# A decoder layer on one core: result columns loaded in a token-major-per-choice order and before the last expert pass, gate and up sums in one PSUM bank, convolution heads in two

## The chip, the cores and the metric

The kernel runs on one core of one Trainium2 chip. The metric is the device time of one execution in microseconds; before the change it is 1064.07 us, the median of three runs (1063.92 to 1064.43). The engines are TensorE (PE; its weight loads are shown as PEld), VectorE (DVE), ScalarE (ACT), GpSimd (POOL) and SyncE (SP, which only issues DMAs here). They run their own instruction streams and wait for each other on semaphores.

## The reference

Sixteen sequences of 128 tokens with 256 channels pass through three blocks, each followed by a residual sum and a layer norm:

```python
x = layernorm(x + attention(x))          # 16 heads of 128, softcap 50, causal, gated by a sigmoid per head
x = layernorm(x + convolution(x, ctx))   # kv = v[:, :, None] * x2[:, None]; y = causal long convolution of kv
                                         # with k per head (length 256) + kv * skip; out = sum_i y * x1
x = layernorm(x + moe(x))

# moe: T = 2048 tokens, D = 256, F = 176, E = 32 experts, TOP_K = 6
scores = softmax(x2d @ wg_router.T); topk_w, topk_idx = top_k(scores, 6); topk_w /= sum(topk_w)
# each expert takes its tokens in order, at most C = 2 * (T * 6 // 32) = 768 of them
ye = (silu(xe @ w_gate) * (xe @ w_up)) @ w_down           # per expert
y  = sum over the 6 choices of ye[choice] * topk_w
sh = silu(x2d @ ws_gate) * (x2d @ ws_up) @ ws_down        # a shared expert, F = 352
moe = y + sh
```

All is float32. Where the kernel needs speed in a large product it splits both factors into a high and a low part and sums three products.

## The kernel before, in words

There are two stages in one program, and all orders are written out by hand.

**Front stage** (to about 760 us). Sequences go in 8 groups of 2. One loop over `n` (END = 180 steps) issues, for every engine, the work of step `n`: attention head `n` (n < 128), the output of head `n - 2`, and head `y = n - 24` of the convolution. The convolution of a head on TensorE writes `y_sum`, a view of the bank `ps_y`; VectorE multiplies that by `cT` into `weighted` (L1209) and reduces it into `outT` (L1236); TensorE may start head `y` when `weighted_ready` has reached `y`, which is when head `y - 1` has been read. From step 130 on, when attention is over, the shared expert is worked in units (`gate_up` and `down`) which the table `units_at` places between the heads. Unit `u` of `gate_up` writes the gate sums into `gate_bank[u % 2]` and the up sums into `up_bank[u % 2]`, four banks in all (`ps_qv`, `ps_s`; `ps_k`, `ps_oT`). Routing follows per group on VectorE: the six choices sorted by expert number (choice 0 is the smallest), places in the queues, and per chosen token a row with 256 channels, a weight and a number, which POOL scatters to `queues`. The number says to which row of `results` the expert's output goes: token-major, `(b * 128 + p) * 6 + k`. Last, `finish_plan` writes `plan`, a small table for extra passes (experts with more than 512 tokens).

**Expert stage** (to about 1002 us). Blocks of 256 rows, two per expert, 62 in a written-out loop, then a pass that is a loop over `extra + 1` rounds of two blocks: extra blocks first, and in the last round blocks 62 and 63 of expert 31. SP loads rows when the blocks ahead have freed a buffer, and weights when the splits into high and low are done. TensorE, ScalarE and VectorE do a block in about 3.7 us. ScalarE writes the block's output into one of three `out` buffers, POOL scatters it in two DMAs of 128 rows (L1671), and VectorE copies the numbers of block `n` (L1727) once the scatters of block `n - 3` have landed. In these inputs there is no extra pass: 64 blocks are loaded and scattered.

**Combination.** The six results of every token are summed onto `base` (input and shared expert). After the loop SP issues, for k = 0 to 4, the column `results_in[:, :, k, :]` of 2 MB into `slots[k]` (L1494), each once the blocks it may depend on have been scattered (choice k of six sorted ones can't be an expert above 26 + k), and column 5 in four parts (L1498) when the last pass has landed. VectorE adds columns 0, 1 and 2 onto `base` (L1777). TensorE adds columns 3, 4 and 5 into eight PSUM banks by matmuls with the identity as weights (L1596, L1599), bank `c` holding sequences 2c and 2c + 1. Per pair VectorE then adds the bank to `base` (L1803), takes statistics (L1808) and means (L1814), and, for the pair before, the reciprocal and shift (L1795, L1796); ScalarE takes the root (L1664) and normalises (L1658), SP stores.

## Time and profile before

| | |
|---|---|
| median of three runs | 1064.07 us |
| profiled execution, device time | 1061.5 us |
| its span, first to last instruction | 1059.8 us |
| PE busy | 978.4 us, 92% |
| DVE busy | 706.6 us, 67% |
| ACT busy | 607.4 us, 57% |
| POOL busy | 574.3 us, 54% |
| DMA moved | 172.72 MB, mean 163 GB/s |
| a column load, issue to landing | 17.5 us |
| a scatter of 128 result rows, issue to landing | 3.8 us |
| a load of a block's rows, issue to landing | 3.0 us |

Times count from the first instruction of one profiled execution. Busy is the time in which an engine worked on an instruction; a DMA's issue isn't counted. "PEclk" is the clock that TensorE was granted, as a share of 2.4 GHz: 1.00 or 0.50, and means between these over a stretch. A matmul in plain float32 is recorded as two instructions, so x4 in a row of identity matmuls is two matmuls. A row ends, in brackets, with how long the engine stood idle before it and what released it. Expert-stage names begin with ex_, the front stage's with fr_, the shared expert's with sh_.

### The profile page before, as it was taken

The numbers are of one execution on the slowest core, as the hardware profiler recorded it, in microseconds if no ns is written. First come the engines' busy times: TensorE is split into PE (matmuls) and PEld (weight loads), VectorE is DVE, ScalarE is ACT, GpSimd is POOL, SyncE is SP. The second block draws the span as 40 slices with busy tenths as digits, with TensorE's granted clock in tenths as the row PEclk, the third lists the DMA queues.
The fourth block names the chain that finished last, engine by engine and source line by source line (L and its number), as shares of the span: only waits on it lengthen the run. The fifth ranks groups of instructions, "written<-read, shape, count | busy, mean of one in ns | idle before, by whom it ended". The sixth has DMA issues, their size and how long they took to land.

```text
span 1059.8 us, 22125 instructions
## 1 busy us (share of the span) xinstructions
PE 978.4 (92%) x7234; PEld 913.8 (86%) x7234; DVE 706.6 (67%) x1919; ACT 607.4 (57%) x1529; POOL 574.3 (54%) x694
## 2 busy tenths in 40 slices
PE   5899999999999999999999997877999999999635
PEld 4899899999999999999999997666799999999612
DVE  3444345556856856856856857777688888888655
ACT  3555644555554554554554554214399999999603
POOL 1233444444566566566566576653467777777600
PEclk9999999999999999999999999999999999999957
DMA  5778655555466543232232137425467667675792
GB/s 170 210 215 235 186 175 170 162 180 179 155 200 206 172 121 99 61 101 95 66 101 90 61 102 244 119 69 171 133 192 218 201 201 220 200 213 175 220 347 83
DMA packets 160546, 172.72 MB, mean 163 GB/s; under 512 B 13894, under 2 KB 147885, under 8 KB 160305
## 3 DMA queue, kind: packets, MB, share of 16 engines
q1 hardware_dynamic: 149680, 146.00, 47.1%
q0 software_dynamic: 10752, 25.29, 6.4%
q8 instruction: 61, 1.00, 0.4%
q14 instruction: 53, 0.43, 0.1%
HBM read 100.42 MB, written 77.11 MB: 168 GB/s over the span
## 4 chain that ended last, share of the span: by engine, by line
PE 70%; issue 7%; DMA 6%; POOL 5%; DVE 5%; ACT 4%; SPq 1%; POOLq 0%; ACTq 0%; DVEq 0%
PE fr_ps_qv L53 5%; PE fr_ps_s L654 4%; PE fr_ps_qv L54 4%; PE fr_ps_qv L55 4%; PE fr_ps_o L644 4%; PE fr_ps_y L628 4%; PE ex_ps_gate L1529 2%; PE ex_ps_gate L1524 2%; PE ex_ps_gate L1525 2%; PE ex_ps_rowsT L1513 2%; PE fr_ps_acc L53 2%; PE fr_ps_acc L55 2%; PE fr_ps_acc L54 2%; POOL queues L841 2%; PE fr_ps_k L53 2%
## 5 line engine op out<-in xcount | busy, mean ns | idle before, releaser
L851 POOL TENSOR_TENSOR fr_probs<-fr_probs,fr_causal 128x256 f32<-128x256 f32 x128 | 99.8, 780 | 294.9 <-ACT fr_probs L787 294.9
L1671 POOL DMA_INDIRECT results<-ex_out,ex_number x128 | 137.1, 1071 | 57.6 <-DVE ex_number L1727 35.4
L783 ACT ACTIVATE fr_capped<-fr_ps_s 128x256 f32<-128x256 f32 x128 | 49.2, 385 | 201.7 <-PE fr_ps_s L654 201.7
L1199 DVE TENSOR_TENSOR fr_oT_lo<-fr_ps_oT,fr_oT_hi 128x256 fp32r<-128x256 f32 x128 | 54.1, 423 | 116.2 <-ACT fr_oT_hi L777 115.7
L841 POOL DMA_INDIRECT queues<-fr_rows,fr_place_i x96 | 97.4, 1015 | 38.4 <-DVE fr_rows L1113 20.8
L858 POOL TENSOR_TENSOR fr_wo_lo<-fr_wo_raw,fr_wo_hi 128x256 fp32r<-128x256 f32 x128 | 98.4, 769 | 4.0 <-ACT fr_wo_hi L792 4.0
L833 POOL TENSOR_TENSOR fr_pairs<-fr_vT,fr_cT 128x256 f32<-128x256 f32 x128 | 81.8, 639 | 20.0 <-PE fr_ps_y L629 16.6
L628 PE MATMUL fr_ps_y<-fr_pairs,fr_toeplitz 128*128 128x256 f32 x256 | 77.3, 384 | 10.5 <-DVE fr_weighted L1209 9.7
L53 PE MATMUL fr_ps_acc<-fr_wo_hi,fr_oT_hi 128*128 128x256 f32 x256 | 82.6, 323 | 2.5 <-issue 2.4
L53 PE MATMUL fr_ps_k<-fr_xT_hi,at_w_hi 128*128 128x256 f32 x256 | 82.7, 323 | 0.0
L1209 DVE TENSOR_TENSOR fr_weighted<-fr_ps_y,fr_cT 128x256 f32<-128x256 f32 x128 | 53.9, 421 | 42.0 <-PE fr_ps_y L629 41.7
L654 PE MATMUL fr_ps_s<-fr_qT,fr_kT 128*128 128x128 f32 x512 | 79.0, 277 | 2.6 <-issue 1.5
L53 PE MATMUL fr_ps_qv<-fr_xT_hi,at_w_hi 128*128 128x256 f32 x256 | 79.5, 311 | 0.0
L644 PE MATMUL fr_ps_o<-fr_v,fr_probs 128*128 128x130 f32 x512 | 78.5, 276 | 0.3 <-POOL fr_probs L851 0.3
L644 PEld LDWEIGHTS fr_ps_o<-fr_v,fr_probs 128*128 128x128 f32 x512 | 72.6, 192 | 6.0 <-POOL fr_probs L851 0.5
L904 DVE COPY fr_v<-fr_ps_qv 128x512 f32<-128x512 f32 x63 | 43.5, 691 | 49.0 <-PE fr_ps_qv L55 48.3
L774 ACT ACTIVATE fr_qT<-fr_ps_qv 128x256 f32<-128x256 f32 x128 | 48.7, 381 | 41.4 <-PE fr_ps_qv L55 37.3
L55 PE MATMUL fr_ps_acc<-fr_wo_hi,fr_oT_lo 128*128 128x256 f32 x256 | 72.3, 282 | 0.0
L54 PE MATMUL fr_ps_qv<-fr_xT_lo,at_w_hi 128*128 128x256 f32 x256 | 72.3, 282 | 0.0
L54 PE MATMUL fr_ps_acc<-fr_wo_lo,fr_oT_hi 128*128 128x256 f32 x256 | 72.2, 282 | 0.0
L55 PE MATMUL fr_ps_qv<-fr_xT_hi,at_w_lo 128*128 128x256 f32 x256 | 72.2, 282 | 0.0
L54 PE MATMUL fr_ps_k<-fr_xT_lo,at_w_hi 128*128 128x256 f32 x256 | 72.2, 282 | 0.0
(287 smaller groups left out, 3400.1 us busy)
## 6 DMA issues: line engine op xcount, KB each, us to landing
queues<-filler SPq DMA_DIRECT2D x48, 516.0 KB, 6.1
ex_rows<-queues SPq DMA_DIRECT2D x64, 258.0 KB, 3.0
fr_wo_raw<-in_L_attn_w_out_dram SPq DMA_DIRECT2D x128, 128.0 KB, 2.1
fr_toeplitz<-padded_kernels SPq DMA_DIRECT2D x32, 512.0 KB, 4.6
results<-zero_row SPq DMA_DIRECT2D x24, 512.0 KB
ex_slot<-results SPq DMA_DIRECT2D x4, 2048.0 KB, 17.5
ew_gate_up<-in_L_ffn_w_gate_dram SPq DMA_DIRECT2D x33, 176.0 KB
ew_gate_up<-in_L_ffn_w_up_dram SPq DMA_DIRECT2D x33, 176.0 KB
```

What stands on the lines that cost most here:

```text
L53: pe.matmul(out, lhs[0], rhs[0], start=first, stop=False, skip_group_check=True)
L54: pe.matmul(out, lhs[0], rhs[1], start=False, stop=False, skip_group_check=True)
L55: return pe.matmul(out, lhs[1], rhs[0], start=False, stop=last, skip_group_check=True)
L628: pe.matmul(y_sum, t[:, 0:P], pairs[:, y % 2], start=True, stop=False, skip_group_check=True)
L644: last = pe.matmul(o_sum[:, b, 0:VW], probs[:, m % 2, b * N:(b + 1) * N], v[:, m // HG % 2, b, m % HG, :], start=True, stop=True, skip_gro ...
L654: last = pe.matmul(ps_s[:, tok], kT[:, tok], qT[:, tok], start=True, stop=True, skip_group_check=True)
L833: pool.tensor_tensor(pairs[:, m % 2], v_h.broadcast_to(full), c_h.broadcast_to(full), ALU.mult)\
L841: pool.indirect_dma_start(queues, bass.IndirectOffsetOnAxis(ap=place_i[:, g % 2, b, k:k + 1], axis=0), rows[b][:, k, :], None, bounds_chec ...
L851: pool.tensor_tensor(half, half, causal[:].unsqueeze(1).broadcast_to([P, GB, N]), ALU.mult)\
L858: pool.tensor_tensor(wo_lo[m % 2][:], wo_raw[m % 2][:], wo_hi[m % 2][:].bitcast(F32), ALU.subtract)\
L1199: dve.tensor_tensor(oT_lo[:], ps_oT[:, 0:T], oT_hi[:].bitcast(F32), ALU.subtract)\
L1671: pool.indirect_dma_start(results, bass.IndirectOffsetOnAxis(ap=number[t.out_slot][:, a:a + 1], axis=0), out[t.out_slot][a][:], None, boun ...
```

## The change

In the front stage, the row number that a scattered result gets is now choice-major: `k * 2048 + p * 16 + b`. A column of a choice is then one run of 16 rows per partition. The gate and up sums of a unit go to the two halves of one bank (`ps_qv` for even, `ps_k` for odd units), and from head 107 on odd heads of the convolution write to `ps_s` and even ones to `ps_y`, so that head `y` waits for head `y - 2` to have been read. The plan has a sixth row, COLUMNS, for which VectorE computes two more small rows.

In the expert stage, SP issues column 0 at the start of each round of the last loop, columns 1 and 2 after the round's rows, then waits for the splits and loads weights, and then issues columns 3 and 4. Each round loads the five columns again, and POOL waits, before it scatters in a round, until the columns of that round have landed where extra blocks will still follow; in the last round the value waited for is one that is already there. VectorE adds only columns 0 and 1 to `base`. TensorE sums columns 2, 3, 4, `base` and column 5, and statistics and normalisation read its banks directly.

```diff
+    def in_bank_s(y):
+        return y + LAG > NIT + 2 and y % 2 == 1
+    def y_sum(y):
+        return y_in_s if in_bank_s(y) else y_in_y
...
-            for bank, w in ((gate_bank[u % 2], gate_w), (up_bank[u % 2], up_w)):
+            for part, w in ((GATE, gate_w), (UP, up_w)):
                 for k in range(KB):
-                    last = pe.matmul(bank[0:size, 0:T], w[:, k, at:at + size], x2T_again[g % NXT][:, k, :],
-                                     start=k == 0, stop=k == KB - 1)
+                    last = pe.matmul(gate_up_bank[u % 2][0:size, part], w[:, k, at:at + size],
+                                     x2T_again[g % NXT][:, k, :], start=k == 0, stop=k == KB - 1, skip_group_check=True)
...
-                pe.wait_ge(weighted_ready, y)
+                pe.wait_ge(weighted_ready, y if in_bank_s(y) == in_bank_s(y - 1) else y - 1)
+                if in_bank_s(y):
+                    pe.wait_ge(capped_ready, NIT)
...
-        pool.iota(tags[:, :, :, 1], [[N * TOP_K, B], [1, TOP_K]], base=0, channel_multiplier=TOP_K,
+        pool.iota(tags[:, :, :, 1], [[1, B], [N * B, TOP_K]], base=0, channel_multiplier=B,
...
+            step(dve.tensor_tensor(is_extra[:], is_extra[:], place_no[:], ALU.add))
+            step(dve.tensor_scalar(listed[:, COLUMNS, :], is_extra[:], 16.0, 1.0, ALU.mult, ALU.add))
...
+        def load_column(k):
+            sp.dma_start(slots[k][:], results_in[:, k]).then_inc(slot_loaded[k], 16)
...
         with sp.Fori(0, extra + 1) as j:
+            all_scattered(PER_EXPERT * (E - TOP_K + 1))
+            sp.wait_ge(extra_landed, held(sp, "passes_landed", j + 1, E + 1))
+            load_column(0)
...
-            sp.wait_ge(hi_split, twice)
-            sp.wait_ge(lo_split, once)
-            sp.wait_ge(down_lo_split, twice)
-            weights.load(sp, LAST_W, e, weights.loaded[LAST_W])
-        for k in range(TOP_K - 1):
-            all_scattered(PER_EXPERT * (E - TOP_K + k + 1))
-            if k == 0:
-                sp.wait_ge(extra_landed, finished[0])
-            sp.dma_start(slots[k][:], results_in[:, :, k, :]).then_inc(slot_loaded[k], 16)
+            for k in range(1, TOP_K - 1):
+                all_scattered(PER_EXPERT * (E - TOP_K + k + 1))
+                load_column(k)
+                if k == 2:
+                    sp.wait_ge(hi_split, twice)
+                    sp.wait_ge(lo_split, once)
+                    sp.wait_ge(down_lo_split, twice)
+                    weights.load(sp, LAST_W, e, weights.loaded[LAST_W])
...
-    results_in = results.rearrange("(b p k) c -> p b k c", p=P, k=TOP_K)
+    results_in = results.rearrange("(k p b) c -> p k b c", p=P, k=TOP_K)
...
-        for k in (TOP_K - 3, TOP_K - 2):
-            pe.wait_ge(slot_loaded[k], 16)
+        for k in range(BY_VECTOR, TOP_K - 1):
+            pe.wait_ge(slot_loaded[k], extra * 16 + 17)
...
+        for c in range(NPAIR):
+            pe.wait_ge(base_added, (BY_VECTOR - 1) * NPAIR + c + 1)
+            pe.matmul(ps_sum[c], ident, flat(base[:, of_pair(c), :]), start=False, stop=False)
...
-                last = act.activation(slots[0][:, b, :], base[:, b, :], ACT.Identity, bias=shift[:, b:b + 1],
+                last = act.activation(slots[0][:, b, :], total(b), ACT.Identity, bias=shift[:, b:b + 1],
...
+            columns = pool.value_load(plan[0:1, COLUMNS, bass.ds(j, 1)], min_val=1, max_val=16 * E + 17)
+            for k in range(TOP_K - 1):
+                pool.wait_ge(slot_loaded[k], columns)
...
-            dve.wait_ge(choices_in_psum, c + 1)
-            part = flat(base[:, of_pair(c), :])
-            dve.tensor_tensor(part, ps_sum[c], part, ALU.add).then_inc(total_ready, 1)
-            if c >= 1:
-                scale_and_shift(c - 1)
-            dve.wait_ge(total_ready, c + 1)
+            dve.wait_ge(total_in_psum, c + 1)
             for b in range(2 * c, 2 * c + 2):
-                last = dve.bn_stats(stats[:, b, :], base[:, b, :])
+                last = dve.bn_stats(stats[:, b, :], total(b))
             steps[0] += 1
             stats_done = steps[0]
             last.then_inc(norm_steps, 1)
+            if c >= 1:
+                scale_and_shift(c - 1)
```

The order of the instructions moves at two places that matter. The first is SP's stream at the last loop, before (the last rows of a pass, the weights, then the columns; ex_slot and la_slot are the column buffers):

```order
L1439 DMA ex_rows<-queues 128x2x258
L1302 ISA
L1302 DMA ew_gate_up<-in_L_ffn_w_gate_dram 128x2x176
L1302 DMA ew_gate_up<-in_L_ffn_w_up_dram 128x2x176
L1304 DMA ew_down<-in_L_ffn_w_down_dram 128x256
L1307 ISA
L1307 DMA ew_down_tail<-in_L_ffn_w_down_dram 48x256 x2
L1476 ISA
L1476 COMPARE_AND_BRANCH
L1412 ISA
L1494 DMA ex_slot<-results 128x16x256 x4
L1494 DMA la_slot<-results 128x16x256
```

And after, from the same rows' load on:

```order
L1454 DMA ex_rows<-queues 128x2x258
L1457 DMA ex_slot<-results 128x4096 x2
L1313 ISA
L1313 DMA ew_gate_up<-in_L_ffn_w_gate_dram 128x2x176
L1313 DMA ew_gate_up<-in_L_ffn_w_up_dram 128x2x176
L1315 DMA ew_down<-in_L_ffn_w_down_dram 128x256
L1318 ISA
L1318 DMA ew_down_tail<-in_L_ffn_w_down_dram 48x256 x2
L1457 DMA ex_slot<-results 128x4096
L1457 DMA la_slot<-results 128x4096
L1494 ISA
L1494 COMPARE_AND_BRANCH
```

Columns 1 and 2 now stand ahead of the weight load and of the wait in front of it, columns 3 and 4 behind it but inside the loop. Column 0 has moved further, ahead of the loop's register loads; SP's rows there, after:

```order
L1318 DMA ew_down_tail<-in_L_ffn_w_down_dram 48x256 x2
L1454 DMA ex_rows<-queues 128x2x258
L1494 UNCONDITIONAL_BRANCH
L1424 ISA
L1457 DMA ex_slot<-results 128x4096
```

Before, the register loads of the plan followed the branch at once. The second place is VectorE's stream for a pair of sequences in the combination. Before (ps_out are the last two banks, the names in brackets are the semaphores waited for):

```order
L1803 TENSOR_TENSOR base<-ex_ps_out,base 128x512 [waits ex_choices_in_psum,ex_base_added]
L1795 RECIPROCAL ex_rstd<-ex_std 128x2 [waits ex_std_ready]
L1796 SCALAR_TENSOR_TENSOR ex_shift<-ex_agg,ex_rstd 128x2 [waits ex_norm_steps]
L1808 BN_STATS ex_stats<-base 128x6 [waits ex_total_ready]
L1808 BN_STATS ex_stats<-base 128x6
L1814 BN_AGGR ex_agg<-ex_stats 128x2 [waits ex_norm_steps]
L1814 BN_AGGR ex_agg<-ex_stats 128x2
```

And after:

```order
L1829 BN_STATS ex_stats<-ex_ps_up 128x6 [waits ex_total_in_psum]
L1829 BN_STATS ex_stats<-ex_ps_up 128x6
L1822 RECIPROCAL ex_rstd<-ex_std 128x2 [waits ex_std_ready]
L1823 SCALAR_TENSOR_TENSOR ex_shift<-ex_agg,ex_rstd 128x2 [waits ex_norm_steps]
L1837 BN_AGGR ex_agg<-ex_stats 128x2 [waits ex_norm_steps]
L1837 BN_AGGR ex_agg<-ex_stats 128x2
```

The addition and its wait are gone, statistics read the bank, and the reciprocal and shift of the pair before stand between statistics and aggregation.

In TensorE's stream the matmuls of the front stage keep their order and only banks and waits change; in the combination 16 more matmuls with the identity stand ahead of those of column 5.

## Rows read from the trace of the kernel before

**Rows 1.** Windows by stage: stretch, length, busy us per engine, PEclk, DMA share, GB/s

```profile
640.00:710.00 70.00, 54.57 (x286) 45.71 (x285) 54.90 (x159) 18.65 (x32) 42.01 (x52) 0.98 0.47 154
760.00:980.00 220.00, 219.04 (x1900) 218.44 (x1899) 191.18 (x447) 202.16 (x530) 159.89 (x143) 1.00 0.68 201
980.00:1004.00 24.00, 18.43 (x151) 17.41 (x150) 14.46 (x36) 16.67 (x44) 14.74 (x16) 1.00 0.65 202
1004.00:1042.00 38.00, 18.80 (x38) 8.27 (x39) 18.21 (x29) 0.90 (x1) 4.04 (x5) 0.69 0.84 270
```

**Rows 2.** Chain that ended last, near the end: start us, us, what

```profile
980.00 4.10 DMA results<-ex_out,ex_number
...
1004.34 18.72 DMA ex_slot<-results
...
1029.35 1.72 PE ex_ps_up L1596 x4
...
1053.10 0.57 DVE base L1803
```

**Rows 3.** Timeline of SP's issues, end: start us, us, engine, line, operation, tiles, count

```profile
974.92 6.01 SPq L1439 DMA_DIRECT2D ex_rows<-queues  x3
991.05 0.37 SPq L1302 DMA_DIRECT2D ew_gate_up<-in_L_ffn_w_gate_dram  x1
...
994.06 16.89 SPq L1494 DMA_DIRECT2D ex_slot<-results  x4
```

**Rows 4.** Windows of 4 us, columns as in the first group

```profile
980.00:984.00 4.00, 4.00 (x37) 4.00 (x37) 2.88 (x7) 3.85 (x11) 3.38 (x4) 1.00 0.65 193
...
1008.00:1012.00 4.00, 0.00 (x0) 0.00 (x0) 4.00 (x7) 0.00 (x0) 0.52 (x2) 0.50 1.09 358
```

**Rows 5.** Timeline of TensorE from the last expert matmul on

```profile
1001.37 0.28 PE L1567 MATMUL ex_ps_out<-ew_down_tail_hi,ex_hidden_hi 112*128 112x256 f32 x1
1023.20 3.75 PE L1596 MATMUL ex_ps_rowsT<-ex_slot,identity 128*128 128x512 f32 x4 [21.55 <-DMA ex_slot<-results]
...
1039.49 1.88 PE L1599 MATMUL ex_ps_rowsT<-la_slot,identity 128*128 128x512 f32 x4
```

**Rows 6.** Timeline of VectorE in the combination, first and last pairs

```profile
1004.81 11.22 DVE L1777 TENSOR_TENSOR base<-base,ex_slot 128x512 f32<-128x512 f32 x16
...
1040.62 0.69 DVE L1803 TENSOR_TENSOR base<-ex_ps_rowsT,base 128x512 f32<-128x512 f32 x1 [18.66 <-PE ex_ps_rowsT L1599]
1041.35 0.76 DVE L1808 BATCH_NORM_STATS2 ex_stats<-base 128x6 f32<-128x256 f32 x2
...
1053.86 0.74 DVE L1808 BATCH_NORM_STATS2 ex_stats<-base 128x6 f32<-128x256 f32 x2
1054.64 0.25 DVE L1814 BATCH_NORM_AGGREGATE ex_agg<-ex_stats 128x2 f32<-128x6 f32 x2
```

**Rows 7.** Scatters landing: timeline of VectorE, then of POOL

```profile
984.22 0.79 DVE L1727 CAST ex_number<-ex_rows 128x2 uint32<-128x2 f32 x1 [0.79 <-DMA results<-ex_out,ex_number]
...
1005.50 1.45 POOL L1671 DMA_INDIRECT results<-ex_out,ex_number  x1 [0.30 <-issue]
...
1011.60 0.27 POOL L1680 TENSOR_TENSOR ex_tick<-ex_tick 128x1 f32<-128x1 f32 x1 [3.35 <-DMA results<-ex_out,ex_number]
```

**Rows 8.** Timeline of ScalarE: pairs that read PSUM, then SBUF

```profile
986.83 0.84 ACT L1612 ACTIVATE ex_out<-ex_ps_out,ex_rows 128x256 f32<-128x256 f32 x2
...
1046.19 1.07 ACT L1658 ACTIVATE ex_slot<-base,ex_shift,ex_rstd 128x256 f32<-128x256 f32 x2
```

**Rows 9.** Tile fr_ps_y: waits; then timelines of VectorE, TensorE, POOL

```profile
  DVE fr_weighted L1209: 9.7, 8
...
664.56 0.42 DVE L1209 TENSOR_TENSOR fr_weighted<-fr_ps_y,fr_cT 128x256 f32<-128x256 f32 x1 [0.69 <-PE fr_ps_y L629]
...
679.04 0.67 PE L628 MATMUL fr_ps_y<-fr_pairs,fr_toeplitz 128*128 128x256 f32 x2 [0.70 <-DVE fr_weighted L1209]
...
704.53 1.40 POOL L841 DMA_INDIRECT queues<-fr_rows,fr_place_i  x1 [0.83 <-DVE fr_rows L1113]
```

More of the change, by code:

```diff
@@ L175, in front_stage @@
     rows = [s.sb(f"rows{n}", [P, TOP_K, W]) for n in range(GB)]
-    counts, listed = s.sb("counts", [1, E]), s.sb("listed", [1, 5, E + 2])
+    counts, listed = s.sb("counts", [1, E]), s.sb("listed", [1, 6, E + 2])
     is_last, is_extra, place_no = s.sb("is_last", [1, E + 2]), s.sb("is_extra", [1, E + 2]), s.sb("place_no", [1, E + 2])
-    N_EXTRA, EXPERT, ROW_A, ROW_B, FREED = range(5)
+    N_EXTRA, EXPERT, ROW_A, ROW_B, FREED, COLUMNS = range(6)
     counts_sum, one_row = s.sb("counts_sum", [1, E]), s.sb("one_row", [1, E])
@@ L188, in front_stage @@
     acc_sum = ps_acc[:].rearrange("p (b c) -> p b c", b=GB)
-    y_sum = ps_y[:, 0:T].rearrange("p (n j i) -> p n j i", n=NT, j=NI)
+    y_in_y, y_in_s = (bank[:, 0:T].rearrange("p (n j i) -> p n j i", n=NT, j=NI) for bank in (ps_y, ps_s))
     gate_sum = ps_misc[:, 0:GB * H].rearrange("p (b h) -> p b h", b=GB)
@@ L625, in tensor @@
                 pe.wait_ge(pairs_ready, y + 1)
-                pe.wait_ge(weighted_ready, y)
+                pe.wait_ge(weighted_ready, y if in_bank_s(y) == in_bank_s(y - 1) else y - 1)
+                if in_bank_s(y):
+                    pe.wait_ge(capped_ready, NIT)
                 t, half = toeplitz[:, y // TH % 2, y % TH], NT // 2
-                pe.matmul(y_sum, t[:, 0:P], pairs[:, y % 2], start=True, stop=False, skip_group_check=True)
-                pe.matmul(y_sum[:, half:2 * half], t[:, P:L], pairs[:, y % 2, 0:half], start=False, stop=True,
+                pe.matmul(y_sum(y), t[:, 0:P], pairs[:, y % 2], start=True, stop=False, skip_group_check=True)
+                pe.matmul(y_sum(y)[:, half:2 * half], t[:, P:L], pairs[:, y % 2, 0:half], start=False, stop=True,
                           skip_group_check=True).then_inc(y_in_psum, 1)
@@ L1208, in vector @@
                 dve.wait_ge(y_in_psum, y + 1)
-                dve.tensor_tensor(weighted[:], y_sum,
+                dve.tensor_tensor(weighted[:], y_sum(y),
                                   cT[:, g % 2, :, ch].unsqueeze(2).broadcast_to([P, NT, NI, NI]), ALU.mult)\
@@ L1362, in expert_and_combination_stage @@
     out = [[s.sb(f"out{n}{a}", [P, D]) for a in range(SUB)] for n in range(NOUT)]
-    tick = s.sb("tick", [P, 2])
+    tick = s.sb("tick", [P, 1 + TOP_K])
     stats, agg = s.sb("stats", [P, B, 6]), s.sb("agg", [P, B, 2])
@@ L1684, in gpsimd @@
         pool.memset(tick[:, 1:2], 0.0).then_inc(extra_landed, 1)
+        for k in range(TOP_K - 1):
+            pool.memset(tick[:, 2 + k:3 + k], 0.0).then_inc(slot_loaded[k], 1)
         pool.wait_ge(results_filled[0], results_filled[1])
@@ L1697, in gpsimd @@
         with pool.Fori(0, extra + 1) as j:
+            columns = pool.value_load(plan[0:1, COLUMNS, bass.ds(j, 1)], min_val=1, max_val=16 * E + 17)
+            for k in range(TOP_K - 1):
+                pool.wait_ge(slot_loaded[k], columns)
             for t in in_loop(j):
@@ L1777, in add_to_base @@
             return dve.tensor_tensor(part, part, flat(slots[k][:, of_pair(c), :]), ALU.add)
-        for k in range(TOP_K - 3):
-            dve.wait_ge(slot_loaded[k], 16)
+        for k in range(BY_VECTOR):
+            dve.wait_ge(slot_loaded[k], extra * 16 + 17)
             for c in range(NPAIR):
@@ L1832, in build @@
         identity, eps = s.sb("identity", [P, P]), s.sb("eps", [P, 1])
[L1833 removed]
+        plan, router = s.sb("plan", [1, 6, E + 2], I32), s.sb("router", [E, D])
         filler, zero_row = s.sb("filler", [P, D + 2]), s.sb("zero_row", [P, D])
```

31 lines of the change are left out of this document (16 added, 15 removed).

## The prediction

> **What bounds the kernel now.** I read the page first, then busy time by stage, then the chain of waits that ended last, then the timelines of single engines around the two places the change touches. The profiled execution took 1061.5 us on the device and spans 1059.8 us, 2.6 us and 4.3 us under the 1064.07 us median of the three runs shown. All sums are made on its span; the difference found goes to the median.
>
> The stages show where there is anything to win. In the expert loop TensorE is busy for 219.04 of 220 us, so nothing done beside it there helps. From 1004 to 1042 us it is busy half the time at a mean clock of 0.69, while the DMA engines are full (0.84 over the stretch) [rows 1]. The chain confirms it: after the last scatter comes one wait of 18.72 us for a column of results, then a run of identity matmuls (TensorE adds columns into PSUM), then VectorE's additions and statistics [rows 2]. So the tail after the last expert matmul (issued 1001.37, results done 1001.65) to the end, 58.1 us, is: waiting for column 3, two columns of sums, one more column, then a VectorE-paced finish.
>
> Why the wait? SP issues the columns only after the last weight load, at 994.06, and that load waited until 991.05 for the last splits, although rows for the last pass were out by about 981 [rows 3]. From then on the engines of the DMA are full: 358 GB/s at 1.09 in a stretch of four [rows 4]. Six columns are 12.58 MB; at 350 GB/s that is 36 us, whatever waits for them.
>
> **Part 1, columns loaded early (the large term).** SP now issues column 0 before it loads the last pass's rows, columns 1 and 2 behind them, and only then stands at the wait for the splits. Column 0 needs blocks 0 to 53 scattered; blocks follow each other every 3.7 us and block 53's scatters landed near 971, so it goes out as soon as SP has issued block 61's rows, about 975.4 [rows 3]. Column 1 follows the last rows at about 981, column 2 block 57's scatter at about 987. Columns 3 and 4 need blocks 59 and 61: about 995 and 999. Each column is now one run of 16 KB per partition instead of 16 runs of 1 KB. At the old rate of 350 GB/s a column takes 6.0 us, so column 2 is in by about 994, column 4 by about 1008. I take the old rate; a better one changes nothing, since no column but 0 to 2 is then near a deadline.
>
> TensorE. Before: it idles 21.55 us, then starts cold: two matmuls (four records, two per matmul) take 3.75 us, and 1.72 once warm [rows 2, 5]. Now it begins with column 2 about 0.4 us after its last expert matmul, without a pause in which its clock could fall (before, the clock was still 1.00 over 980 to 1004 with pauses of 1.2 us [rows 1]). It has 5 x 8 = 40 matmuls instead of 24: columns 2, 3, 4, the base, column 5. At 1.72 / 2 = 0.86 us each, the 32 ahead of column 5 take 27.5 us. Columns 3 and 4 are wanted at 1008.9 and 1015.8, the base at 1022.6: VectorE's additions for columns 0 and 1 are the same 16 instructions that took 11.22 us from 1004.81 [rows 6], so they are done by 1016.1. Column 5 goes out when the last pass has landed, 1011.6 as before [rows 7], and is in by about 1019, 10 us ahead of its use. So from 1002 the tail hangs on TensorE alone: column 5 starts at 1001.65 + 0.4 + 27.5 = 1029.5 (1039.49 before [rows 5]). From there to VectorE's first operation was 1.13 us (1040.62): first statistics at 1030.7 instead of 1041.35 [rows 6]. That is **-10.7 us**.
>
> Finish. Before, statistics of pair 0 start at 1041.35 and of pair 7 at 1053.86: 1.79 us a pair. The addition out of PSUM held 0.57 of it [rows 2]. It is gone; statistics read PSUM. I bound that unknown by the nearest pairs: the 512-wide addition takes 0.66 us with a PSUM operand against 0.68 without (11.22 over 16 is 0.70 with the full DMA beside it), so equal. The wait between statistics and aggregation (0.78 for two instructions of 0.67 in all) is now filled by the reciprocal and shift of the pair before. A pair is then 0.67 + 0.19 + 0.08 + 0.17 = 1.11 us at best and 1.79 - 0.57 = 1.22 at worst; I take 1.15. ScalarE needs 0.21 for the root and 1.07 for two normalisations from SBUF; from PSUM two like ones took 0.84 [rows 8], so it keeps up at about 1.1 and could set 1.28 if PSUM brings nothing. TensorE gives a pair every 0.86. Seven steps: 7 x (1.15 - 1.79) = **-4.5 us** (-3.6 if ScalarE sets it, -4.8 at best). From the last statistics to the end were 5.94 us; with the quicker normalisation -0.2. Part 1 without side effects: -10.7 - 4.5 - 0.2 = **-15.4 us**.
>
> **Side effect: scatters beside columns.** Three columns now move between 975 and 994, where the DMA engines had room (0.65 busy in 980 to 984 [rows 4]), beside the scatters of blocks 55 to 60. VectorE copies the numbers of block n only when block n-3's scatter has landed, and everything behind it on VectorE (the splits, the next products) waits, and TensorE for those. This is already tight once: at 984.22 it waits 0.79 us for a scatter issued at 980.00, which took 4.1 us [rows 2, 7]. Beside full 1 KB loads a scatter took 6.1 us (issued 1005.50, landed by 1011.60) [rows 7]. So 2.0 us more per landing: block 59's copy slips 2.0 us, block 60's and 61's have 0.7 us and none of slack beyond that. Ends: 0 (the loads find the gaps) and +6.7 (a scatter waits for a whole column of 6.0 us, worked out below). I take **+2.5 us**, from the 6.1 us row. The last rows, issued at 980 and wanted at 991.5, land in 3 us and have room for 6 more. The dummy weight load keeps its place. POOL's new register load and five waits per pass lie in the 5.2 us in which it waited for ScalarE before its first tick; they are satisfied at once, since there is no extra pass in these inputs (64 blocks were scattered). The two extra VectorE rows in the plan cost 0.4 us in a stretch in which POOL's twelve scatters set the time: nothing.
>
> The Trainium skill (DMA: Bandwidth & Descriptors, Queues, rings and completion order) says that a DMA engine turns to another queue only after it has drained a whole packet of some 9 to 17 descriptors. A column gives each engine 8 runs of 16 KB, so by that rule a scatter that comes behind one could wait for the whole column; the 6.1 us row, with 1 KB runs, doesn't show this. By it the side effect would be nearer +6.7 than +2.5.
>
> **Part 2, the convolution in two banks.** After attention ends (about 650 us) TensorE waited 8 times, 9.7 us in all, for VectorE to read the one bank [rows 9]. Most of that is no gain: VectorE, busy for 54.9 of the 70 us from 640 to 710 [rows 1], set the pace, and its own order is unchanged. What counts is where VectorE then waited for TensorE. I followed both queues from 657 to 705. At 664.56 VectorE waits 0.69 us for a convolution that could have run while it worked on places: saved. At 679.04 TensorE waits 0.70 us (0.86 with the restart) and then is itself the pace until 693: saved. Behind 693 VectorE sets the pace to the tags that release POOL's scatters at 704.53 [rows 9], and these lead, through twelve scatters, to the last group's routing. Together **-1.5 us**. Bounds: 0 if POOL or the last group's normalisation holds; -3.5 if the two later waits (1.14 and 1.60 us, with a slow stretch of matmuls behind) count too. Gate and up in one bank cost nothing: the same matmuls in the same order, read only after both are complete, and the next unit still has the other bank.
>
> **Sum.** -15.4 + 2.5 - 1.5 = -14.4 us; span 1045.4, against the median **1049.7 us**.
>
> **Rivals.**
> A. The scatters hold the loop up. With a scatter landing after 4 + 6.0 = 10 us, block 59's copy slips 5.8, block 61's another 0.9: +6.7 instead of +2.5. For: at 984.22 there is no slack; against: the loads are only three and the stretch is half empty. Time: 1064.07 - 15.4 + 6.7 - 1.5 = 1053.9.
> B. The side effect is nothing and both banks pay in full: -15.4 - 3.5 = -18.9, 1045.2. For: the later waits of 1.14 and 1.60 us; against: POOL's chain from 704.53 was released by VectorE.
> C. TensorE doesn't get or keep its clock for the 40 matmuls. Place: the sums from 1002. At half clock one takes 1.87 us (3.75 / 2) against 0.86, so 1.02 more. The clock was at 0.50 from 1008 to 1024 after a long idle stretch [rows 4] and rose with these same matmuls. If column 2 is late and TensorE idles some us, each cold pair costs 2.0 us (3.75 - 1.72) beside the wait. The gain of 14.4 is gone at 14 matmuls at the half level; with all 40 it is 40 x 1.02 = 41 us worse, less what is saved: about 1090. This is the case that ends slower.
> D. The change doesn't do what it says: a wait for the register value holds column 0 or the last pass until the scatters are all out, so that columns start at 994 as now. Three columns at 6.0 us then bring column 2 to about 1012, TensorE's 32 matmuls bring column 5 to 1040, where it stands now, and only the finish and the banks gain: -4.5 - 1.5, so 1058.
>
> **How the numbers follow.** Forecast 62%, A 15%, B 14%, C 3%, D 6%. The forecast's own range is 1046.5 to 1053 (tail +-1.5, banks +-1.5, scatters -2.5 to +2). The range 1044.5 to 1057 takes in A and B and leaves out C, D's upper part and 1 to 2 us beyond B. Faster by over 0.2% (2.1 us, about what a measurement of this kernel can tell from no change): all but C and the tail of D, 0.96; same 0.01; slower 0.03.
>
> **What would show it.** In the new profile: SP's first column issue near 975 to 976; the idle time before TensorE's first identity matmul under 1 us and its clock at 1.00; 40 matmuls at 0.86 us in one run from 1002 to 1037; VectorE waiting for TensorE before the first statistics, which come about 10 us earlier, and then a pair every 1.1 to 1.2 us; TensorE's waits for the weighted product in the front stage down from 9.7 us to under 4, and the first rows of the expert stage only 1 to 2 us earlier. Wrong would be: a second identity column that waits for its load, a VectorE wait for a scatter over 3 us before 992, last expert matmuls later than 1004 (less what the front stage gained), or cold matmuls in the sums.

## The result, and the profile after

| | before | after |
|---|---|---|
| median, range (runs) | 1064.25 us, 1063.92 to 1067.22 (4) | 1049.06 us, 1048.68 to 1049.39 (4) |
| ratio, 95% interval | | 0.9851, 0.9833 to 0.9869 |
| profiled execution, its span | 1061.5, 1059.8 us | 1049.39, 1047.7 us |
| DMA packets on the page | 160546 | 149408 |

The change makes the kernel 15.2 us faster (1.3 to 1.7%); forecast were 14.4 us less and 1049.7 us. Run again on another chip it took 1049.7 us (1047.8 to 1052.8) against 1064.17, ratio 0.9871 (0.9847 to 0.9895). The sizes inside the sum were less good than the sum, and that is what most of the experiments are about.

By stage, the answer to [rows 1] (columns as there): the expert loop is as full as before, 980 to 1004 has lost TensorE time (17.64 us busy, clock 0.93), and the tail is now full at clock 1.00.

```profile
760.00:980.00 220.00, 219.04 (x1903) 218.66 (x1901) 191.50 (x448) 202.92 (x532) 161.32 (x143) 1.00 0.69 208
980.00:1004.00 24.00, 17.64 (x134) 16.83 (x132) 12.26 (x30) 12.45 (x34) 11.11 (x11) 0.93 0.95 368
1004.00:1042.00 38.00, 35.77 (x90) 16.31 (x90) 20.40 (x64) 10.19 (x26) 6.48 (x8) 1.00 0.41 145
```

The end of the chain of waits, for [rows 2]: the wait of 18.72 us for a column is gone; in its place stand one of 8.37 us for a scatter, inside the loop, then all of TensorE's sums in one run, then ScalarE's normalisations.

```profile
981.46 8.37 DMA results<-ex_out,ex_number
992.44 0.48 ACT ex_out L1634
993.05 0.55 PE ex_ps_out L1580
...
1005.97 1.72 PE ex_ps_rowsT L1615 x4
...
1033.43 0.87 PE ex_ps_rowsT L1621 x2
1034.33 0.77 DVE ex_stats L1829 x2
...
1038.95 0.91 ACT ex_slot L1680 x2
```

SP's issues, for [rows 3]. Column 0 goes out at 974.27, columns 1 and 2 at 980.34 and about 990, column 3 at 996.43, column 4 at 1005.21, column 5 at 1015.62.

```profile
974.27 0.36 SPq L1457 DMA_DIRECT2D ex_slot<-results  x1
979.15 0.96 SPq L1454 DMA_DIRECT2D ex_rows<-queues  x2
980.34 9.88 SPq L1457 DMA_DIRECT2D ex_slot<-results  x2
...
996.43 0.35 SPq L1457 DMA_DIRECT2D ex_slot<-results  x1
1005.21 0.35 SPq L1457 DMA_DIRECT2D la_slot<-results  x1
1015.62 1.95 SPq L1517 DMA_DIRECT2D la_slot<-results  x4
```

VectorE's number copies of blocks 57 to 61, then its first statistics, for [rows 6, 7]: where one wait of 0.79 us for a scatter stood, there are two of 1.93 and 3.08 us.

```profile
975.32 0.57 DVE L1754 CAST ex_number<-ex_rows 128x2 uint32<-128x2 f32 x1
978.98 0.17 DVE L1754 CAST ex_number<-ex_rows 128x2 uint32<-128x2 f32 x1
984.54 0.39 DVE L1754 CAST ex_number<-ex_rows 128x2 uint32<-128x2 f32 x1 [1.93 <-DMA results<-ex_out,ex_number]
990.30 0.17 DVE L1754 CAST ex_number<-ex_rows 128x2 uint32<-128x2 f32 x1 [3.08 <-DMA results<-ex_out,ex_number]
992.94 0.17 DVE L1754 CAST ex_number<-ex_rows 128x2 uint32<-128x2 f32 x1
...
1034.33 0.76 DVE L1829 BATCH_NORM_STATS2 ex_stats<-ex_ps_rowsT 128x6 f32<-128x256 f32 x2 [13.97 <-PE ex_ps_rowsT L1621]
```

Around the second of these waits TensorE stood idle for 4.28 us, and then its clock was at half the full level for some 3 us. Two views of the changed kernel, TensorE's timeline (the first matmul behind the pause, and the first of the last pass) and stretches of two us:

```profile
993.05 0.55 PE L1580 MATMUL ex_ps_out<-ew_down_hi,ex_hidden_hi 128*128 128x256 f32 x1 [4.28 <-ACT ex_out L1634]
...
997.91 0.38 PE L1543 MATMUL ex_ps_up<-ex_rowsT_hi,ew_main_hi 128*128 128x256 f32 x1 [1.12 <-ACT ex_rowsT_hi L1627]
```
```profile
989.00:991.00 2.00, 0.00 (x0) 0.00 (x0) 0.70 (x3) 0.00 (x0) 1.01 (x2) 1.00 0.50 139
991.00:993.00 2.00, 0.00 (x0) 0.00 (x0) 1.85 (x6) 1.33 (x4) 0.00 (x0) 0.95 0.84 262
993.00:995.00 2.00, 1.95 (x9) 1.98 (x10) 0.53 (x2) 0.72 (x2) 0.97 (x1) 0.50 1.00 414
995.00:997.00 2.00, 1.79 (x11) 1.55 (x10) 0.00 (x0) 0.63 (x3) 1.68 (x2) 0.70 0.90 356
997.00:999.00 2.00, 1.09 (x9) 1.10 (x10) 1.29 (x2) 0.96 (x2) 1.25 (x2) 1.00 1.09 367
```

**Where the 12.1 us between the two profiles came from.** The program is the same up to the end of attention, yet the last query projection is issued at 637.66 before and 638.92 after: +1.3, by chance. From there to the first expert matmul (761.24, 760.74): -1.8. To the number copy of block 57: -0.3. From that copy to POOL's first tick of the last pass, a span that I call *loop* below: 24.68 before (976.11 to 1000.79), 29.78 after (975.32 to 1005.10): +5.1. From the last expert matmul (1001.37, 1005.68) to the first statistics, *sums* below: 39.98 to 28.65: -11.3. From there to the end, *finish*: 18.45 to 13.37: -5.1. Sum: -12.1. The medians differ by more because the profiled run of before was a quick one (1061.5 against 1064.25).

### The profile page after: what moved, and what is told of

The parts are those of the page before. It is cut to its first block, busy times and chain, and to the rows that moved or that the text cites. A ratio compares the mean times of both kernels' runs of the same rounds, so it can differ in the third digit from the quotient of the medians.

```text
span 1047.7 us, 22181 instructions
## 1 busy us (share of the span) xinstructions
PE 991.9 (95%) x7266; PEld 922.7 (88%) x7266; DVE 695.3 (66%) x1905; ACT 606.1 (58%) x1529; POOL 576.7 (55%) x700
## 2 busy tenths in 40 slices
DMA packets 149408, 172.72 MB, mean 165 GB/s; under 512 B 13893, under 2 KB 135596, under 8 KB 148528
## 4 chain that ended last, share of the span: by engine, by line
PE 77%; issue 5%; ACT 5%; DVE 5%; DMA 4%; POOL 3%; SPq 0%; ACTq 0%; POOLq 0%; DVEq 0%
PE fr_ps_qv L53 5%; PE fr_ps_s L663 5%; PE fr_ps_qv L54 5%; PE fr_ps_qv L55 5%; PE fr_ps_o L653 5%; PE fr_ps_y L637 4%; PE fr_ps_acc L53 3%; PE fr_ps_acc L55 3%; PE ex_ps_gate L1548 3%; PE ex_ps_gate L1543 3%; PE ex_ps_gate L1544 3%; PE fr_ps_acc L54 3%; PE ex_ps_rowsT L1532 2%; PE fr_ps_k L53 2%; DMA fr_wo_raw<-in_L_attn_w_out_dram 2%
## 5 line engine op out<-in xcount | busy, mean ns | idle before, releaser
L1220 DVE TENSOR_TENSOR fr_weighted<-fr_ps_y,fr_cT 128x256 f32<-128x256 f32 x117 | 49.3, 421 | 40.2 <-PE fr_ps_y L638 40.0
L637 PE MATMUL fr_ps_y<-fr_pairs,fr_toeplitz 128*128 128x256 f32 x234 | 69.7, 379 | 5.9 <-DVE fr_weighted L1220 5.9
L663 PEld LDWEIGHTS fr_ps_s<-fr_qT,fr_kT 128*128 128x128 f32 x512 | 67.3, 191 | 6.9 <-issue 3.5
```

The lines of the kernel that those rows point to most:

```text
L637: pe.matmul(y_sum(y), t[:, 0:P], pairs[:, y % 2], start=True, stop=False, skip_group_check=True)
L663: last = pe.matmul(ps_s[:, tok], kT[:, tok], qT[:, tok], start=True, stop=True, skip_group_check=True)
```

## The experiments

All twelve, in three groups of four, each group on one chip with runs of the kernel before. Loop, sums and finish are read off each trace between the same instructions as above; they don't depend on where a run's front stage ended, which makes them far sharper than the medians. There is one trace for each line of the table. The medians of different groups come from different chips; between groups, the ratios to the kernel before are to be compared.

| kernel | run length | loop | sums | finish | median us (range) | ratio (95%) |
|---|---|---|---|---|---|---|
| before | 1 KB | 24.68 | 39.98 | 18.45 | | |
| after | 16 KB | 29.78 | 28.65 | 13.37 | 1049.06 (1048.7 to 1049.4) | 0.9851 (0.9833 to 0.9869) |
| e1 banks only | 1 KB | 24.68 | 39.39 | 18.43 | 1062.93 (1061.4 to 1065.2) | 0.9986 (0.9969 to 1.0003) |
| e2 columns only | 16 KB | 29.76 | 28.64 | 13.37 | 1053.08 (1049.7 to 1056.0) | 0.9880 (0.9851 to 0.9908) |
| e3 late columns | 16 KB | 24.44 | 43.53 | 13.36 | 1059.77 (1058.4 to 1061.9) | 0.9959 (0.9943 to 0.9976) |
| e4 small runs | 1 KB | 26.05 | 28.64 | 13.31 | 1045.28 (1044.7 to 1046.6) | 0.9822 (0.9796 to 0.9848) |
| e5 after again | 16 KB | 28.97 | 28.65 | 13.36 | 1049.70 (1047.8 to 1052.8) | 0.9871 (0.9847 to 0.9895) |
| e6 one early | 16 KB | 26.35 | 34.25 | 13.29 | 1050.00 (1047.0 to 1052.9) | 0.9866 (0.9842 to 0.9891) |
| e7 by three | 16 KB | 24.80 | 29.26 | 13.30 | 1044.12 (1041.9 to 1048.1) | 0.9812 (0.9786 to 0.9838) |
| e8 4 KB | 4 KB | 25.82 | 28.64 | 13.32 | 1045.92 (1044.5 to 1048.0) | 0.9835 (0.9810 to 0.9859) |
| e9 by three, small | 1 KB | 25.69 | 23.70 | 13.28 | 1040.84 (1039.8 to 1043.0) | 0.9757 (0.9730 to 0.9785) |
| e10 by three, 4 KB | 4 KB | 25.72 | 23.35 | 13.36 | 1042.66 (1041.0 to 1048.0) | 0.9779 (0.9750 to 0.9808) |
| e11 8 KB | 8 KB | 26.25 | 28.64 | 13.37 | 1046.69 (1044.9 to 1051.5) | 0.9820 (0.9790 to 0.9851) |
| e12 pieces | 4 KB | 25.92 | 28.64 | 13.31 | 1048.31 (1044.2 to 1053.2) | 0.9829 (0.9798 to 0.9861) |

My theory going in: the three early columns hold scatters up in the loop and cost about 5 of the 15 us that they bring; the rivals are that the layout and the finish carry the gain and early issue nothing, and that any load, whatever its runs, costs the same.

### e1, e2: each part alone

e1 is the kernel before with the front stage's part of the diff (`in_bank_s`, `y_sum(y)`, `gate_up_bank`); e2 is the changed kernel with one edit:

```diff
     def in_bank_s(y):
-        return y + LAG > NIT + 2 and y % 2 == 1
+        return False
```


> The kernel before with part 2 alone: gate and up sums in one bank, the convolution's heads in two. By the prediction's term the front stage ends 1.5 us earlier and nothing else moves: 1064.2 - 1.5 = 1062.7 us. By what the changed kernel's trace suggests (the transposes of the output came 4.8 us earlier, but the scatters of POOL in the front stage ended only 0.5 to 1.1 us earlier, and the first rows of the expert stage 0.8) it is -0.8: 1063.4. If VectorE alone set the pace there, 0: 1064.2.

> The changed kernel with the convolution back in one bank (gate and up still share one). The rest of the change should stay whole: 1049.1 + 1.5 = 1050.6 us by the prediction's term for the banks, 1049.9 by what the changed kernel's trace suggests, 1049.1 if the banks bring nothing. TensorE's waits for the weighted product should come back from 5.9 to 9.7 us.

e1's median ratio says -1.5 us (-3.3 to +0.3). TensorE's waits for the weighted product are 5.9 us in 2 places in e1, as in the changed kernel, and 9.7 in 8 in e2, as before [rows 9]:

```profile
PE fr_ps_y L637 <- DVE fr_weighted L1218: 5.9, 2, 3.0
```
```profile
PE fr_ps_y L637 <- DVE fr_weighted L1220: 9.7, 8, 2.5
```

A sharper number comes from all 14 traces: from the last query projection to the first expert matmul, the two kernels with one bank need 123.6 and 125.5 us, the twelve with two banks 121.9 on average (120.5 to 124.4). That is -2.6 us, with about 1 us of scatter in each; all three readings (-1.5, -1.8 of the two profiles, -2.6) are within the bounds of the forecast; the interval of the first takes in zero. e2's median of 1053.08 is above all that I expected of it (1049.1 to 1050.6); by the ratios (0.9880 against 0.9851 and 0.9871) the banks are worth 0.9 to 3.1 us. Loop, sums and finish of e2 are those of the changed kernel, so the parts don't touch each other.

### e3: the layout and the finish without early issue

```diff
         with sp.Fori(0, extra + 1) as j:
-            all_scattered(PER_EXPERT * (E - TOP_K + 1))
-            sp.wait_ge(extra_landed, held(sp, "passes_landed", j + 1, E + 1))
-            load_column(0)
...
-            for k in range(1, TOP_K - 1):
...
+        for k in range(TOP_K - 1):
+            all_scattered(PER_EXPERT * (E - TOP_K + k + 1))
...
+            load_column(k)
```


> The changed kernel, but all columns are issued after the last weight load again, as before the change; layout, 40 matmuls and statistics out of PSUM stay. If early issue carries the first-statistics term: the loop ends as before (5.1 us earlier than in the changed kernel), weights and three columns at about 5.3 us each bring column 2 to about 1012, TensorE starts cold there (+3) and needs 27.5 us to column 5: first statistics near 1043.6 instead of 1034.3, so about 1058 us. A rival says that shape and finish carry most and the early loads buy back only what they cost the loop: then the time is within 2 us of the changed kernel, 1047 to 1051. The landing of the scatters around block 59 should be back at 4.1 us, with no VectorE wait over 1 us for one.

1059.77 us: theory held, rival not. No VectorE wait for a scatter is left in the loop, 24.44 us. But the sums take 43.53 us: TensorE waits for column 2, comes back cold, and then has 40 matmuls where the kernel before had 24 [rows 5].

```profile
1013.44 3.75 PE L1614 MATMUL ex_ps_rowsT<-ex_slot,identity 128*128 128x512 f32 x4 [12.05 <-DMA ex_slot<-results]
1016.99 2.73 PE L1614 MATMUL ex_ps_gate<-ex_slot,identity 128*128 128x512 f32 x4
1019.55 1.88 PE L1614 MATMUL ex_ps_up<-ex_slot,identity 128*128 128x512 f32 x4
```

So the -11.3 us of the sums is early issue (43.53 to 28.65: -14.9) less what the rest of the change costs without it (39.98 to 43.53: +3.6: 16 more identity matmuls, in part paid for by a shorter wait, 12.05 us where it was 21.55, for an earlier column and faster loads). Of early issue's 14.9 us the loop gives 5.3 back. The finish, -5.1, stands by itself.

### e4, e8, e11, e12: how long the runs of a column are

e4 puts the rows back in the old order, so only the layout of the change is undone:

```diff
-        pool.iota(tags[:, :, :, 1], [[1, B], [N * B, TOP_K]], base=0, channel_multiplier=B,
+        pool.iota(tags[:, :, :, 1], [[N * TOP_K, B], [1, TOP_K]], base=0, channel_multiplier=TOP_K,
...
-    results_in = results.rearrange("(k p b) c -> p k b c", p=P, k=TOP_K)
+    results_in = results.rearrange("(b p k) c -> p k b c", p=P, k=TOP_K)
```

e8 and e11 have `"(q k p b) c -> p k q b c"` with q = 4 and 2, and row numbers to match; e12 keeps the order of the change and cuts the DMA (the values that are waited for follow):

```diff
-            sp.dma_start(slots[k][:], results_in[:, k]).then_inc(slot_loaded[k], 16)
+            for b in range(0, B, 4):
+                sp.dma_start(slots[k][:, b:b + 4, :], results_in[:, k, b:b + 4]).then_inc(slot_loaded[k], 16)
```


> The changed kernel with the results' rows in the old order, so that a column is 16 runs of 1 KB per partition instead of one of 16 KB; issue times and sums are the same. Theory L (the load as such slows the scatters: the DMA engines are full from 975 to 988 either way): VectorE's waits for scatters stay near 5.0 us, time 1049 to 1050.5, a column taking 6.0 instead of 5.3 us off the path. Theory P (a scatter waits behind long runs): with 1 KB runs the landing falls from 8.4 to about 6 us, the waits to 2 to 2.5 us, time about 1046.5. The Trainium skill (DMA: Bandwidth & Descriptors, Queues, rings and completion order) speaks for P, if long descriptors make a long packet.

> The changed kernel with columns in 4 runs of 4 KB per partition, between the 16 KB of the change (loop 5.1 us longer than before, by the time from the number copy of block 57 to POOL's first tick) and the 1 KB of small_runs (1.4 us longer). If the time a scatter waits grows with the run in front of it: a loss between, 2 to 4 us, so 1046 to 1048. If there is a step and 4 KB is on its far side, 5.1 and 1049; on its near side, 1.4 and 1045.3.

> The changed kernel with columns in 2 runs of 8 KB per partition. Loop against before, from the number copy of block 57 to POOL's first tick: 1 KB +1.4, 4 KB +1.1, 16 KB +4.3 to +5.1 us. Theory R: a DMA engine serves the two queues in turn, one run each; a scatter has 8 rows per engine, and each waits for one run of the column. A run of 16 KB takes 5.3 / 8 = 0.66 us on an engine, so 8 of them 5.3 us, of 8 KB 2.7 us, of 4 KB 1.3 us, of 1 KB 0.3 us. 8 KB is then between: loop +2 to +3 us, 1047. Theory S (a step at some length above 4 KB, through which the whole column is ahead): +4.3 to +5.1 us and 1049 to 1049.7, or with the step above 8 KB +1.1 and 1045.9. The Trainium skill (DMA: Bandwidth & Descriptors, Queues, rings and completion order) has an engine drain a packet of some 9 to 17 descriptors before it turns; by that rule the 8 runs of a column, or 16 of 8 KB, go ahead of a scatter in either case, and the loss is as with 16 KB.

> The changed kernel with its rows in the changed order (a partition's 16 rows of a column lie together), but each column is loaded by four DMAs of 4 KB per partition. If the length of one run in a DMA decides and not where the rows lie: as four_kb, loop +1.1 us, 1046 us (SP's nine further issues of about 0.4 us lie in its waits, but may push the last rows 1 us later, which have room for 6). If where the rows lie decides: +4.3 to +5.1 us, 1049 to 1050.

Theory P held in its direction: at nearly the same issue times (e12 issues four loads for one) the loop loses 1.4 us with 1 KB, 1.1 with 4 KB, 1.6 with 8 KB, 1.2 with 4 KB in pieces, and 5.1, 5.1 and 4.3 with 16 KB in one run (after, e2, e5). The medians alone would not show it, since the intervals of the ratios overlap (e4 0.9796 to 0.9848, after 0.9833 to 0.9869); e12's median lies between its two forecasts, and its loop decides. Where the rows lie doesn't matter (e12), the length of a run does; theory R (in turn, one run each: 8 KB halfway, +2 to +3 us) is wrong, the loss jumps somewhere above 8 KB. By the rule of the Trainium skill that I put beside it (DMA: Bandwidth & Descriptors, Queues, rings and completion order) 8 KB would have cost as much as 16; these runs don't agree with that use of it.

Why a step? VectorE's waits for scatters grow less than the loss: 3.8 us in all in e4 (theory P had expected 2 to 2.5), 3.9 in e8, 4.4 in e11, 5.0 in the changed kernel. But with short runs they stand at blocks 59 and 61, one with slack behind it, and TensorE's longest pause is 1.2 to 1.5 us; with 16 KB block 60 waits too, TensorE stands 4.28 us (e2: 4.15), and the clock falls. The same two blocks in e11, number copies and TensorE's pauses:

```profile
984.50 0.17 DVE L1755 CAST ex_number<-ex_rows 128x2 uint32<-128x2 f32 x1 [2.82 <-DMA results<-ex_out,ex_number]
987.00 0.17 DVE L1755 CAST ex_number<-ex_rows 128x2 uint32<-128x2 f32 x1
991.16 0.24 DVE L1755 CAST ex_number<-ex_rows 128x2 uint32<-128x2 f32 x1 [1.56 <-DMA results<-ex_out,ex_number]
```
```profile
987.11 0.35 PE L1581 MATMUL ex_ps_out<-ew_down_hi,ex_hidden_hi 128*128 128x256 f32 x1 [1.16 <-ACT ex_out L1635]
989.74 0.35 PE L1581 MATMUL ex_ps_out<-ew_down_hi,ex_hidden_hi 128*128 128x256 f32 x1 [1.21 <-ACT ex_out L1635]
```

In all three traces with 16 KB and three early columns the clock was at 0.50 for a time behind the pause, in none of the others in this stretch. What that cost is read from TensorE's first matmul behind the pause to its first of the last pass: 4.86 us in the changed kernel (993.05 to 997.91 above), 4.81 in e2, 4.94 in e5, and 3.47 to 3.57 in the eleven others, as here in e4:

```profile
989.65 0.35 PE L1580 MATMUL ex_ps_out<-ew_down_hi,ex_hidden_hi 128*128 128x256 f32 x1 [1.25 <-ACT ex_out L1634]
...
993.16 0.38 PE L1543 MATMUL ex_ps_up<-ex_rowsT_hi,ew_main_hi 128*128 128x256 f32 x1 [0.97 <-ACT ex_rowsT_hi L1627]
```

So the clock is 1.3 to 1.4 us of the 2.7 to 4.0 us that 16 KB costs over short runs, and the longer landing is the rest. The longest scatter in the chain of the loop took 8.37 us in the changed kernel, 8.39 in e2 and 7.49 in e5, but 5.8 to 6.4 in the six kernels with runs of 1 to 8 KB and three early columns; e4's:

```profile
978.04 6.20 DMA results<-ex_out,ex_number
```

The last pass shows the same with no clock in it. Its last scatter to POOL's tick, with the column queue full beside it: 6.1 us before (1 KB) [rows 7], 9.2 in e3, 9.4 in e6, 9.0 in e7 (16 KB). In the changed kernel, with less of the queue left by then, it is 5.5. Why a scatter lands later beside runs of 16 KB no run here shows, and between 8 and 16 KB nothing was tried.

### e5: the changed kernel again

> The changed kernel once more, unedited, beside the three others of this group on the same chip: 1049.1 us, by the first measurement; up to 2 us off if the front stage comes later or earlier, as its last query projection did between 637 and 645 us in profiles of kernels that are the same up to there. From VectorE's number copy of block 57 (975.3 us there) to POOL's first tick of the last pass 29.8 us as before.

1049.7 us, loop 28.97 where I expected 29.8. The waits fell otherwise (3.48, 0.86, 0.69 us) and TensorE's first pause was 1.82 us (busy for 0.63 of the 2 us from 988.24 on), yet the clock fell here as well, from about 990.3. So the loss is of 4.3 to 5.1 us, not one number.

### e6, e7: one column early, and a lighter share for TensorE

```diff
-    BY_VECTOR = 2
+    BY_VECTOR, BY_TENSOR, EARLY = (2, 3), (0, 1, 4), 1
```

(e7: `(2, 3, 4), (0, 1), 1`). `EARLY` is the first column that is issued behind the last weight load; the loops of TensorE and VectorE run over the two tuples.

> The changed kernel with its long runs, but only column 0 goes out in the loop; columns 1 to 4 follow the last weight load, and TensorE adds columns 0, 1 and 4 while VectorE adds 2 and 3. Theory P (scatters stand behind long runs of columns 1 and 2): column 0 is through before the scatters of 978.9 and after are issued, the loop gets its 5.1 us back, all else stays: 1044 us, VectorE's waits for scatters under 1 us. Rival (one column is enough to hold the scatters): waits of 2 to 3 us, 1047. Second rival (the columns now come too late): column 2 lands after 1004, base and TensorE wait, 1046 to 1049.

> As one_early, but VectorE adds three columns (2, 3, 4) and TensorE two (0, 1): 32 identity matmuls instead of 40. TensorE's path to column 5 is 8 x 0.86 = 6.9 us shorter; VectorE's 24 additions take 16.8 us from 3 us after the last expert matmul, and column 5 has to be in 20.6 us after it instead of 27.5. If TensorE alone set the tail: 1044 - 6.9 = 1037. If column 4 comes at about 1015.5 and holds VectorE's third round: about 1.5 us less gain, 1038.5. If the column loads themselves (all but one issued after 993) set it: 1041 to 1044.

e6's 1050.00 us lies above its forecast and both rivals (the second, columns too late, had 1046 to 1049); e7's 1044.12 is at the top of its last case (the loads set it, 1041 to 1044). The loop came back, wholly in e7 (24.80) and in part in e6 (26.35, one wait of 3.06 us: column 0 alone is sometimes enough to hold block 56's scatter). But columns 1 to 4 now start at 994, and e6's TensorE waits for column 4 and is cold again; e7's waits for the base, because VectorE began column 2 only at 1009.20 and had 17 additions to make first. First e6, then e7:

```profile
1019.42 3.55 PE L1615 MATMUL ex_ps_rowsT<-la_slot,identity 128*128 128x512 f32 x4 [3.64 <-DMA la_slot<-results]
```
```profile
1020.28 3.78 PE L1618 MATMUL ex_ps_rowsT<-base,identity 128*128 128x512 f32 x4 [4.23 <-DVE base L1804]
1009.20 4.91 DVE L1804 TENSOR_TENSOR base<-base,ex_slot 128x512 f32<-128x512 f32 x8 [3.75 <-DMA ex_slot<-results]
```

Holding columns back to spare the scatters costs as much as it saves (e6: sums +5.6, loop -3.4); short runs spare them for nothing.

### e9, e10: both lessons together

Runs of 1 KB (e9) or 4 KB (e10), three columns early, `BY_VECTOR, BY_TENSOR, EARLY = (1, 2, 4), (0, 3), 3`.

> Columns in runs of 1 KB, three of them issued in the loop as in the changed kernel, VectorE adds columns 1, 2 and 4, TensorE 0 and 3 (32 identity matmuls, not 40). Loop as in small_runs (1.4 us over before, from the number copy of block 57 to POOL's first tick), columns on time. TensorE's path to column 5 is 6.9 us shorter; VectorE's 17th addition ends about 12 us after it starts, 1.5 us after TensorE wants the base: 1045.3 - 6.9 + 1.5 = 1040 us. If column 5 sets it (issued about 10.5 us after the last expert matmul, 7 us to land), TensorE waits no longer than 0 to 1 us for it: 1040 to 1041. If the trade moves the bound to VectorE altogether: 1043 or more.

> As by_three_small, with runs of 4 KB: 1045.9 - 6.9 + 1.5 = 1040.5 us, the same as with 1 KB within 1 us; loop 1.1 us over before; column 5 lands sooner after its issue (6 instead of 7 us).

e9 took 1040.84 us, as expected, the best of all: 0.9757 of before, where the change gave 0.9851 and 0.9871. Its loss in the loop is 1.0 us, expected 1.4, and TensorE waits 1.64 us for the base, expected 1.5; column 5 is on time.

```profile
1017.49 1.98 PE L1618 MATMUL ex_ps_rowsT<-base,identity 128*128 128x512 f32 x4 [1.64 <-DVE base L1804]
```

e10 has the same loop and slightly shorter sums; its median is 1.8 us higher, with one run at 1048.0, and the two intervals overlap: which run length is better is not settled.

## Why the prediction was right, and which of its terms were not

**The sum** was -14.4 us; the medians gave -15.2 and, on the second chip, -14.5. The two profiles gave -12.1, or -13.4 without the 1.3 us by which the later one was behind before the change's first instruction. So the right total hides one term that was too small by half, and that it came out is in part luck: the loop took 2.6 us more than allowed for, sums and finish gave 1.0 us more, and the banks, by the traces, up to 1.1 us more.

**First statistics, forecast -10.7, measured -11.3.** The mechanism was as described: no pause before the first identity matmul, 40 of them at 0.86 us at clock 1.00 (the 32 ahead of column 5 took 27.47 us on the timeline, 1005.80 to 1033.27, forecast 27.5), VectorE waits for TensorE. The 0.6 us is nearly all in front of them: the first starts 0.12 us after the last expert matmul started, where I had 0.68; from column 5's first matmul to the first statistics it took 1.06 us, forecast 1.13. What I didn't say and e3 shows: this term is a difference of -14.9 and +3.6. TensorE's larger share is no gain in itself: once the wait was gone it was the longest thing in the tail (e9: -4.9 us against e4, with 32 matmuls), which the prediction's own 27.5 us of sums against VectorE's 11.2 could have told.

**Finish, forecast -4.7, measured -5.1.** A pair every 1.05 us on VectorE, not 1.15: the reciprocal and the shift fill the whole gap. ScalarE is the slower by a hair, 1.09 (0.18 and 0.91 in the chain for the root and two normalisations out of PSUM), so the end of the chain lists it. From the last statistics to the end it took 6.03 us, before 5.94: the 0.2 us that I gave for quicker normalisations didn't come. They are quicker by less than I thought, 1.00 to 1.05 us for two on the timeline against 1.07 from SBUF [rows 8], 0.91 against 0.98 in the chains. Two lines of ScalarE's timeline after, then one of the chain before:

```profile
1037.57 0.29 ACT L1686 ACTIVATE ex_std<-ex_agg,eps 128x2 f32<-128x2 f32 x1
1037.76 1.01 ACT L1680 ACTIVATE ex_slot<-ex_ps_rowsT,ex_shift,ex_rstd 128x256 f32<-128x256 f32 x2
```
```profile
1055.22 0.98 ACT ex_slot L1658 x2
```

**Scatters beside columns, forecast +2.5, measured +5.1 (second time +4.3): the step that failed.** The direction was right, the price was not, and only in part the place. I had block 59's copy slip by 2.0 us and block 60's covered by 0.7 us of slack. Counted from the copy of block 57, block 59's slipped by 1.1 us (8.11 to 9.22) and block 60's by 3.8 (11.22 to 14.98), because the scatter that it waits for took 8.4 us, where my price came from the 6.1 us landing beside runs of 1 KB and the change makes runs of 16 KB. TensorE started again 3.8 us late, and then came what I had looked for only in the sums: behind a pause of 4.28 us the clock was at half, which cost 1.3 us more. 3.8 + 1.3 is the 5.1. It is also outside the +2 us that I had allowed this term (e5's 4.3 is inside). For 1 KB the price was right or a little high: e4 lost 1.4. I had the end +6.7 from a scatter that waits for a whole column; the truth lies between, by another route. My sign "a wait for a scatter over 3 us before 992" did come (3.08 us at 990.30), and so did "last expert matmul later than 1004" (1005.68); by the prediction's own words these stand for rival A, which at 1053.9 was still further from the medians than the forecast. Rival C's mechanism was real, but in the loop and for 3 us.

**Banks, forecast -1.5**, measured -1.5 (-3.3 to +0.3) by e1 and -2.6 by the traces. TensorE's waits fell to 5.9 us, not under 4: two are left, of 2.98 and 2.91 us, in which TensorE still waits for VectorE to read a bank.

**Further signs.** Column 4 went out at 1005.2, not 999, since block 61's scatters were late with the loop; nothing waited for it. Column 5 went out in four parts from 1015.6 to 1017.2, not at 1011.6; each took 4.3 to 7.2 us to land, so all were in by 1024.4, 9 us ahead of the first use at 1033.27. Rival D is out: column 0 was issued at 974.27. (POOL's first tick of the last pass shows a wait for a column in the changed kernel's trace; in e5, the same program, it shows ScalarE's last results, which came at that moment in both.)

## What to carry to other kernels

When a bulk load is pulled ahead into a stretch that still has small latency-bound DMAs on another queue, price those at the run length that the load will have, not at that of the rows you happen to find: here 1 to 8 KB per run cost a loop 1.0 to 1.6 us and 16 KB 4.3 to 5.1 at the same bytes and issue times. A wait that stops TensorE is to be priced with the clock behind it (here 1.3 to 1.4 us). And when a wait for data is gone, look again at who does which share of the work behind it: here moving one column from TensorE to VectorE was worth another 4.9 us of sums (e4 to e9).
